# Pacing the row gathers of a pairwise interaction kernel: another count of pieces per group of four

**Trace summary.** How to read it: one execution, slowest core, us unless ns; L and a number is a source line. 1 busy time by engine, 2 the same in 40 slices (tenths; PEclk the granted TensorE clock), 3 DMA queues, 4 the chain that set the end, 5 groups by cost and what they waited for, 6 DMA issues and landing times.

```text
span 584.1 us, 8849 instructions
## 1 busy us (share of the span) xinstructions
PE 421.7 (72%) x2440; PEld 223.8 (38%) x2440; DVE 333.8 (57%) x289; ACT 331.8 (57%) x2479; POOL 294.5 (50%) x356
## 2 busy tenths in 40 slices
PE   0140059468857697669988789177989799999998
PEld 0030023224433343335444344043545355445546
DVE  0000047446656475556578577056688689988780
ACT  0000047368478266762574569355558689789862
POOL 6777535555544463445545434655555406667240
PEclk9985569679779797888979989678999999999999
DMA  8999401211100010011101000101101000000000
GB/s 140 170 168 163 80 12 35 68 21 20 21 14 17 19 21 15 19 19 19 20 13 22 16 16 13 25 19 19 20 19 21 17 3 2 2 1 2 2 1 0
DMA packets 44679, 18.86 MB, mean 32 GB/s; under 512 B 39764, under 2 KB 40280, under 8 KB 44632
## 3 DMA queue, kind: packets, MB, share of 16 engines
q1 hardware_dynamic: 36120, 8.86, 11.6%
q0 software_dynamic: 8512, 9.45, 8.4%
HBM read 18.29 MB, written 0.00 MB: 31 GB/s over the span
## 4 chain that ended last, share of the span: by engine, by line
PE 34%; DVE 7%; another core or an unknown queue 6%; issue 3%; ACT 0%; DVEq 0%; ACTq 0%
PE left L816 10%; PE left L811 10%; PE z_sum L837 5%; DVE z_nat L672 2%; DVE row_products L663 2%; PE turned L855 2%; PE turned L776 1%; PE turned L877 1%; PE left L824 1%; PE left L855 1%; DVE column_products L643 1%; DVE column_products L651 1%; DVE column_products L655 1%; PE turned L886 1%
## 5 line engine op out<-in xcount | busy, mean ns | idle before, releaser
L596 POOL DMA_INDIRECT rows<-in_tbl_dram,ids_sb x256 | 241.6, 944 | 212.5 <-DVE column_products L655 77.4
L708 ACT ACTIVATE row_products<-row_products 128x64 f32<-128x64 f32 x1200 | 287.3, 244 | 22.7 <-issue 18.0
L708 ACT ACTIVATION_READ_ACCUMULATOR row_products<-row_products 128x1 f32 x1200 | 228.4, 190 | 18.8 <-issue 18.4
L655 DVE TENSOR_TENSOR column_products<-left,X 128x1024 f32<-128x1024 f32 x104 | 125.2, 1218 | 118.0 <-remote 86.5
L663 DVE TENSOR_TENSOR row_products<-left,rows 128x1024 f32<-128x1024 f32 x120 | 143.0, 1217 | 80.5 <-remote 38.9
L816 PE MATMUL left<-w_sb,X 64*128 64x512 f32 x480 | 138.1, 669 | 68.4 <-issue 54.2
L811 PE MATMUL left<-X,w_sb 64*128 64x256 f32 x960 | 141.9, 428 | 55.9 <-DVE row_products L663 30.7
L811 PEld LDWEIGHTS left<-X,w_sb 64*128 64x128 f32 x960 | 101.2, 211 | 116.4 <-DVE row_products L663 42.8
L691 ACT ACTIVATE X<-turned 128x512 f32<-128x512 f32 (+1 forms) x34 | 19.3, 567 | 144.4 <-remote 72.7
L816 PEld LDWEIGHTS left<-w_sb,X 64*128 64x128 f32 x480 | 44.7, 201 | 114.9 <-issue 84.3
L613 POOL TENSOR_TENSOR row_products<-row_products 128x512 f32<-128x512 f32 (+4 forms) x75 | 45.4, 606 | 52.8 <-DVE row_products L663 48.1
(11 more groups left out here) (30 smaller groups left out, 80.5 us busy)
## 6 DMA issues: line engine op xcount, KB each, us to landing
rows<-in_tbl_dram,ids_sb POOLq DMA_INDIRECT x256
w_sb<-in_W_top_dram SPq DMA_DIRECT2D x1, 512.0 KB
w_sb<-in_L_rec_W_dram SPq DMA_DIRECT2D x1, 496.0 KB
w_sb<-in_L_rec_W_dram SPq DMA_DIRECT2D x1, 480.0 KB
w_sb<-in_L_rec_W_dram SPq DMA_DIRECT2D x1, 464.0 KB
w_sb<-in_L_rec_W_dram SPq DMA_DIRECT2D x1, 448.0 KB
w_sb<-in_L_rec_W_dram SPq DMA_DIRECT2D x1, 432.0 KB
w_sb<-in_L_rec_W_dram SPq DMA_DIRECT2D x1, 416.0 KB
```

Of the source, the lines that this page charges most:

```text
L596: pool.indirect_dma_start(out=rows[:, q % 2 * QT + t, f * D:(f + 1) * D], out_offset=None, in_=tables[f], in_offset=bass.IndirectOffsetOnA ...
L655: nc.vector.tensor_tensor(to, of, X[:, n:n + 2, :].rearrange("p g b -> p (g b)").unsqueeze(1).to_broadcast([P, 2, BANK]), ALU.mult).then_i ...
L708: ins = nc.scalar.activation(product, product, ACT.Copy, accum_out=z_nat[:, tile, column:column + 1])
```

**Starting point.**

| | before |
|---|---|
| median of 3 runs | 583.75 us (582.8 to 584.56) |
| the profiled execution's own time | 586.02 us |
| its span | 584.1 us |
| TensorE busy | 421.7 us (72%) |
| VectorE busy | 333.8 us (57%) |
| ScalarE busy | 331.8 us (57%) |
| GpSimd busy | 294.5 us (50%), 241.6 us of it 256 gathers |
| mean granted clock of TensorE | 0.88 |

**Computes.**

```python
e = jnp.stack([tbl_0[ids[:, 0]], ..., tbl_31[ids[:, 31]]], axis=1)      # 1024 x 32 x 64
xi, xj = e[:, idx_i, :], e[:, idx_j, :]                                 # all pairs i < j
z = jnp.sum(jnp.einsum('bpd,pde->bpe', xi, W) * xj, axis=-1)            # 1024 x 496
h = jnp.concatenate([z, dense_ctx], axis=1)
h = jnp.maximum(h @ W_top1 + b_top1, 0.0)
h = jnp.maximum(h @ W_top2 + b_top2, 0.0)
y = h @ W_top3
```

**Change tried.** Each group of four gathers g to g+3 (one pair of fields, as before) now waits for 0.95 pieces for each gather beyond the first 32, which is 3.8 for each pair beyond the first eight. In the first quarter there is a second count, half a piece for each gather beyond the first 16, and the larger of the two is taken. Neither is ever larger than `WITHIN`: the pieces that need only pairs of fields gathered at least three pairs earlier. The first gather that waits is the 25th (g = 24, for one piece); the last pair waits for 209 pieces, before for 173. `landed` now follows the gathers one by one, with 1.25 us for each, and the plan of the work is made with it; `X_WAIT`, the pieces between two transpositions in the plan, goes from 14 to 10.

```diff
-X_WAIT, MLP_WAIT = 14, 20
+X_WAIT, MLP_WAIT = 10, 20
...
-GATHER, LANDING, W_FIRST, W_PAIR = 5.0, 9.5, 6.0, 0.1
+GATHER_FIRST, GATHER, LANDING, W_FIRST, W_PAIR = 3.5, 1.25, 6.0, 6.0, 0.1
...
-PACED, PIECES_APART = 12, 3.4
-
-
-def pieces_before(q, m):
-
-    n = FP * q + FP - 1 - m
-    return max(0, int((n - PACED) * PIECES_APART))
+
+GATHERS = 4 * FP * QUARTERS
+GROUP, AHEAD, APART, LAG = 4, 32, 0.95, 3
+FIRST_AHEAD, FIRST_APART = 16, 0.5
+
+
+def first_gather(q, m):
+    return 4 * (FP * q + FP - 1 - m)
+
+
+def within(m):
+
+    columns, rows = make_work()
+    return sum(min(k for k, _ in x[2]) >= m if x[0] == "columns" else x[2] >= m for x in columns[:COLUMN_PIECES]) \
+        + sum(x[3] >= m for x in rows[:ROW_PIECES])
+
+
+WITHIN = [within(FP - n) for n in range(FP + 1)]
+
+
+def pieces_before(g):
+
+    if g % GROUP:
+        return 0
+    n = int(max((g - AHEAD) * APART, (g - FIRST_AHEAD) * FIRST_APART if g < 4 * FP else 0))
+    if g // 4 - LAG <= FP:
+        n = min(n, WITHIN[max(0, g // 4 - LAG)])
+    return max(0, n)
...
     def landed(self, q, m):
 
-        end = GATHER * (FP * q + FP - m)
-        if q >= 2:
-            if not self.done(q - 2):
+        last = first_gather(q, m) + 3
+        while len(self.gathered) <= last:
+            g = len(self.gathered)
+            begin = self.gathered[-1] if g else GATHER_FIRST
+            if g == first_gather(1, FP - 1):
+                begin += CHUNKS * GATHER
+            if g in (first_gather(2, FP - 1), first_gather(3, FP - 1)):
+                before = g // (4 * FP) - 2
+                if not self.done(before):
+                    return None
+                begin = max(begin, max(e for e, x in zip(self.end, self.work) if x[1] == before) + SIGNAL)
+            n = pieces_before(g)
+            if n > len(self.end):
                 return None
-            end = max(end, max(e for e, x in zip(self.end, self.work) if x[1] == q - 2) + GATHER * (FP - m))
-        for n in range(m, FP):
-            if pieces_before(q, n) > len(self.end):
-                return None
-            if pieces_before(q, n):
-                end = max(end, self.end[pieces_before(q, n) - 1] + GATHER * (n - m + 1))
-        return end + LANDING
+            if n:
+                begin = max(begin, self.end[n - 1] + SIGNAL)
+            self.gathered.append(begin + GATHER)
+        return self.gathered[last] + LANDING
...
                 for m in range(FP - 1, -1, -1):
-                    if pieces_before(q, m):
-
-                        pool.wait_ge(multiplied, pieces_before(q, m))
-                    for t in range(QT):
-                        for f in (2 * m, 2 * m + 1):
-                            pool.indirect_dma_start(
...
+                    for n in range(4):
+                        t, f = n // 2, 2 * m + n % 2
+                        before = pieces_before(first_gather(q, m) + n)
+                        if before:
+
+                            pool.wait_ge(multiplied, before)
+                        pool.indirect_dma_start(
...
```

More of the change, by code:

```diff
@@ L170, in __init__ @@
         self.fill, self.held, self.x_work = None, False, 0
-        self.end = []
+        self.end, self.gathered = [], []
         self.left = [0.0] * RING
@@ L590, in _ @@
                 for m in range(FP - 1, -1, -1):
-                    if pieces_before(q, m):
-                        pool.wait_ge(multiplied, pieces_before(q, m))
-                    for t in range(QT):
-                        for f in (2 * m, 2 * m + 1):
-                            pool.indirect_dma_start(
-                                out=rows[:, q % 2 * QT + t, f * D:(f + 1) * D], out_offset=None, in_=tables[f],
-                                in_offset=bass.IndirectOffsetOnAxis(ap=ids_sb[:, QT * q + t, f:f + 1], axis=0),
-                            ).then_inc(rows_gathered[q % 2][m], 16)
+                    for n in range(4):
[4 more added lines that the diff above has]
+                        pool.indirect_dma_start(
+                            out=rows[:, q % 2 * QT + t, f * D:(f + 1) * D], out_offset=None, in_=tables[f],
+                            in_offset=bass.IndirectOffsetOnAxis(ap=ids_sb[:, QT * q + t, f:f + 1], axis=0),
+                        ).then_inc(rows_gathered[q % 2][m], 16)
             halvings = 0
```

**Effect.** Change in run time: -6.3%.

| | before | after |
|---|---|---|
| median | 584.15 us (582.8 to 585.84, 4 runs) | 547.21 us (543.84 to 551.28, 4 runs) |
| ratio | | 0.9369 (95% interval 0.9296 to 0.9442) |
| span of the profiled execution | 584.1 us | 541.7 us |
| mean granted clock of TensorE | 0.88 | 0.928 |
| last gather sent at | 460.6 us | 471.8 us |

A forecast was written before the change was run, and what follows sets the result against it. Bound by instruction issue while gathers are sent: start gains 15 to 25 us, moved gathers lose 14, split eights give 20, run of 16 about 8, end loses about 5; net about 30 us, so 553 us, range 527 to 577.

The forecast's parts named there:

- The predicted direction: Whole kernel: faster with chance 0.85, the same with 0.05, slower with 0.10.
- the mechanism of long runs: While GpSimd sends gathers without a pause, engines with ready inputs stand; VectorE holes 2.3 us for four, 15.11 us for 16.
- The rival: Loss per gather, not per run, and first quarter waits for its rows: about 590 us; slower given 0.10.
- The start: First 52 gathers, back to back until 68.25 us: start comes 15 to 25 us earlier, as backlog and weights drain sooner.
- The moved gathers: 24 gathers leave the dead start: six more groups of four in the working phase, 2.4 us each, 14 us lost.
- Runs of eight: Later gathers: some ten runs of eight split into fours give 2 us each, 20 us.
- The run of 16: Run from 357.34 us, with a VectorE hole of 15.11 us: split, it gives about 8 us.
- The end: End of the kernel: about 5 us lost, as GpSimd, gathering longer, takes fewer row sums.

**Why the prediction was right in its sum, in part by luck, and wrong in several of its terms.**

**The main cause.** A long run of gathers without a pause stops the other engines, and the waits of the change take the longest runs apart: the new waits with an order of instructions still planned by the old model took 0.953 of the time before, the complete change beside them 0.947. The first run went from 52 gathers to 24, and the fourth of the 248 pieces came at 44.2 us instead of 81.9 us; a run of 16 in the last quarter, with a hole of 15.11 us in VectorE, is gone; of the lead of 63.1 us at piece 141 the end kept 42.8 us. With the run of 52 alone put back, the kernel took 574.9 us against 562.4 us on chips of the same speed. It was 33 us behind at piece 4 and 14 us at piece 31, since 9 gathers instead of 32 were then to be sent beside these pieces. The predicted direction held, and so did the mechanism of long runs; 547.2 us lies by the 553 us of the forecast, in its range of 527 to 577 us. The rival, a loss for each gather and not for each run, did not come true: VectorE's mean idle time for each gather before the change was 0.6 us in runs of four, 0.8 us in runs of eight and 1.0 us in the run of 16.

**The start was under-sized.** The forecast gave it 15 to 25 us, because it let backlog and weights share the blame. It measured 37.7 us. The weights had no visible part in it: with most of them held back in the kernel before until the gathers had landed, ScalarE's third copy still came at 77.14 us, 41 us after its transposition, while the DMA engines moved 28 GB/s. In the changed kernel, with a pause of 5 us after 24 gathers, six pieces were through by 47.3 us, although the weights were still coming at 166 GB/s.

**The moved gathers.** The forecast charged 14 us for six groups, 24 gathers, that leave the dead start; it was seven groups, 28 gathers. Until piece 31 the lead fell from 37.7 to 27.3 us, 10 us, with 36 gathers beside these pieces instead of 28, and it was back at 38.0 us by piece 63. The size looks right, but most of the moved gathers had not been paid for there: at piece 171 there were 44 still to send, before 7.

**Runs of eight were not split: this step failed.** The forecast had ten of them turn into fours, for 20 us. After the change there are 16 runs of eight, not fewer than the ten of before, with 5.6 us of idle VectorE each instead of 6.1. The wait does not separate neighbouring groups: while a group of four takes 5 us to send, VectorE passes enough pieces that the next group's count has often been reached. A count of pieces is a limit to how far gathers may run ahead; it puts no pause between them. The 20 us came all the same: from piece 31 to piece 131 the lead grew by 20.7 us, with 107 gathers instead of 111 and VectorE idle for 64.8 us instead of 82.3 us. What shortened these holes was not isolated, and on two slower chips the same stretch took the changed kernel 211.6 us and the kernel before, with its weights loaded later, 220.0 us, a gain of 8 us. So it is in part luck that the sum came out near: this term was won without the step that was to win it, and what the start and the run of 16 gave beyond the forecast was offset by the end.

**The run of 16 was worth about twice what was said.** The forecast had 8 us; between pieces 131 and 141 the lead grew by 15.0 us. It was not the wait alone that could remove it. The new order of instructions with the old waits lost that run as well, since the buffer came free at piece 124 instead of 130, and was 3.2% faster than the kernel before. Order and waits do not add up: the order alone took 0.968 of the time before, the waits alone 0.953 and both 0.947.

**The end was under-sized.** The forecast lost 5 us there, by row sums that GpSimd could no longer take. GpSimd did take fewer (10 instead of 15), but the larger part is the gathers themselves: with 3.8 pieces for each pair they last until piece 209 instead of piece 170, beside work that before ran almost without them at 1.51 us a piece. From piece 171 to piece 246 the lead fell by 16.4 us (59.1 to 42.8 us), 14.6 us of it by piece 209, while gathers were still sent. These are the two stretches from piece 171 to piece 209, before and after (start and end, length, then busy us of PE, PEld, DVE, ACT and POOL with their instructions, granted clock, DMA share, GB/s):

```profile
451.80:511.40 59.60, 55.47 (x352) 28.24 (x352) 50.81 (x44) 47.79 (x361) 25.55 (x42) 0.97 0.03 6
...
392.70:466.90 74.20, 60.02 (x359) 30.06 (x360) 50.94 (x44) 50.20 (x381) 37.73 (x40) 0.91 0.09 19
```

VectorE did the same 44 instructions and was idle for 23.3 us instead of 8.8 us, with 40 gathers sent instead of 7.

**Why neither half alone would have done.** With the new order, the first quarter's waits alone took 0.976 of the time before and the later waits alone 0.975, no better than the new order without any of them (0.968); the complete change took 0.947. The first quarter's alone let loose 32 gathers in a row at 100.6 us, in which VectorE took one piece in 37.7 us; the later ones alone left the 52 at the start. A count that holds gathers back needs all later counts to move with it, or the run forms at the first wait that has already been met.

**What stays open** is what the engines wait for inside a run. It is not the DMA engines' bandwidth: with the weights held back, the long stand was the same at a DMA share of 0.17. Nor does this stand end with a fetched block of instructions: in the kernel before one block moved at 40.8 us, as it began, but from 42 to 76 us the queues that moved anything were these two (packets, MB, share of 16 engines), and no instruction queue is among them:

```profile
q1 hardware_dynamic: 11892, 3.03, 71.6%
q0 software_dynamic: 800, 0.82, 14.2%
```

The Trainium skill, "Runtime: NRT & Kernel Launch", section "Instruction fetch mechanics", says that each sequencer fetches its next block of instructions through a DMA queue of its own while it executes, mostly hidden. The trace agrees, as no such block lies at the end of this stand. Whether gathers spaced evenly in time, without any wait for a count, would cost less was not tried.

**What to carry to other kernels.**

Look at how long GpSimd sends indirect DMAs without a pause, and at what the other engines do meanwhile: a hole in several engines at once, put down to "remote" or "issue", whose inputs are long ready, is the sign. When a pacing count is changed at one place, list where the next counts stand against the pieces done by then; overdue counts form a new run. And a gain at the start is worth what the end leaves of it: compare two traces by the time of the n-th piece, since sums of busy time would not have shown the 16 us given back.

**What the runs showed of the hardware.**

The engines stand still longer than the run: in the kernel before GpSimd's 52nd gather was sent by 68.3 us and the DMA engines moved nothing from 70 to 76 us, yet VectorE's third piece came at 75.75 us and ScalarE's copy at 77.87 us (start and end, length, busy us of PE, PEld, DVE, ACT and POOL with their instructions, granted clock, DMA share, GB/s):

```profile
64.00:70.00 6.00, 0.00 (x0) 0.00 (x0) 0.00 (x0) 0.00 (x0) 3.34 (x4) 0.50 0.14 26
70.00:76.00 6.00, 0.00 (x0) 0.00 (x0) 0.25 (x1) 0.00 (x0) 0.00 (x0) 0.50 0.00 0
```

Instructions themselves do not get slower: VectorE's two most frequent kinds of multiplication take 1217 to 1218 ns in the mean before and after; the time lies between them. A frozen stretch is paid for once more behind it, by the clock: the granted clock was 0.50 (1.2 GHz) after the long stand, and the same eight matmuls took 3.78 us at 78.57 us of the kernel before and 1.91 us at 92.58 us, when the clock was back at 1.00.

```profile
78.57 3.78 PE L816 MATMUL left<-w_sb,X 64*128 64x512 f32 x8 [38.42 <-issue]
...
92.58 1.91 PE L816 MATMUL left<-w_sb,X 64*128 64x512 f32 x8
```
